# The row-max broadcast issued ahead of the next piece's scores on TensorE, in a fused perceiver layer

## The edit

On TensorE, the broadcast of the row maxima of piece t-1 is issued ahead of the scores of piece t. Before, it was issued behind them. Nothing else is moved, and no instruction is added or removed. The urgent steps keep their order; where the scores are issued late in the step, the broadcast keeps its place among the other matmuls.

```diff
@@ -1555,6 +1555,8 @@
                     average(tail, 0)
                 if not wide or urgent:
                     values(1)
+                if last is not None and not urgent:
+                    row_max(last)
                 if now is not None and early(t):
                     scores(now)
                 if urgent:
@@ -1567,8 +1569,6 @@
                     row_max(last)
                     sort_features(feats)
                 else:
-                    if last is not None:
-                        row_max(last)
                     if tail == B:
                         average(tail, 0)
                     if wide:
```

## The computation

```python
def _get_graph_features(feats, inds_list, perm, W_lin, b_lin, k=K):   # K = 10, N = 512, C = 32
    ...
    x16 = x.astype(jnp.float16).astype(jnp.float32)
    qh = x16.reshape(B * N, k, nheads, headdim)
    scores = jnp.einsum('bihd,bjhd->bhij', qh, qh) / np.float32(np.sqrt(headdim))
    attn = jax.nn.softmax(scores, axis=-1)
    out = jnp.einsum('bhij,bjhd->bihd', attn, qh).reshape(B * N, k, total)
    fused = out @ W_lin.T + b_lin
    return fused.reshape(B, N, k, 64)
...
h1 = jnp.einsum('oc,bnkc->bonk', W_conv1, g1)
h1 = _lrelu(_instance_norm(h1, (2, 3)))
feats1 = h1.max(axis=-1)
# the same once more for g2, h2, feats2; then
f3 = jnp.concatenate([feats, feats1, feats2], axis=1)
h3 = jnp.einsum('oc,bcn->bon', W_conv3, f3)
return _lrelu(_instance_norm(h3, (2,)))
```

## Where the time went without the edit

| quantity | value |
|---|---|
| median of 3 runs | 337.28 us (336.12 to 341.42) |
| the profiled execution: its own time | 339.92 us |
| the profiled execution: its span | 338.0 us |
| PE (matmul) busy | 238.5 us, 71% |
| PEld (weight load) busy | 139.2 us, 41% |
| DVE busy | 242.8 us, 72% |
| ACT busy | 109.2 us, 32% |
| POOL busy | 73.7 us, 22% |
| mean granted TensorE clock | 0.861 of full speed |

### Profiler output for the unedited kernel

One profiled execution on the slowest core, in us unless ns is written; L12 is line 12 of the kernel. 1 busy time (PEld: TensorE's weight loads), 2 busy tenths in 40 slices (PEclk: granted clock), 3 DMA queues, 4 the chain that ended last, 5 costly groups with the idle time before them and its releaser, 6 DMA issues. The chain is left out here.

```text
span 338.0 us, 8454 instructions
## 1 busy us (share of the span) xinstructions
PE 238.5 (71%) x3499; PEld 139.2 (41%) x3499; DVE 242.8 (72%) x681; ACT 109.2 (32%) x207; POOL 73.7 (22%) x67
## 2 busy tenths in 40 slices
PE   2101778187678886976898978999987895199671
PEld 2100327133445443743445654755643621065440
DVE  5888996958837789576897669798898662547143
ACT  7300355334244453264543245424433000000100
POOL 6000860631124320124410124321010000100000
PEclk9999999789679997697998597999999555569977
DMA  6700000263007430004530058640610074000000
GB/s 190 281 0 0 0 1 4 25 70 32 3 11 79 46 41 2 4 2 43 57 32 3 2 202 248 65 46 2 222 82 2 3 197 106 0 0 2 0 2 16
DMA packets 74786, 17.92 MB, mean 53 GB/s; under 512 B 72774, under 2 KB 73094, under 8 KB 73980
## 3 DMA queue, kind: packets, MB, share of 16 engines
q1 hardware_dynamic: 74076, 13.77, 22.0%
q10 hardware_dynamic: 672, 3.60, 2.9%
HBM read 12.69 MB, written 0.13 MB: 38 GB/s over the span
## 5 line engine op out<-in xcount | busy, mean ns | idle before, releaser
L1470 PE MATMUL v_ps<-qc,wv 128*128 128x512 f16 (+2 forms) x216 | 56.0, 391 | 5.4 <-DVE vt L983 4.2
L983 DVE STREAM_TRANSPOSE vt<-v_ps 128x512 f32<-128x512 f32 (+2 forms) x72 | 44.2, 643 | 8.7 <-PE v_ps L1470 8.0
L1496 PEld LDWEIGHTS z_ps<-px,vt 128*32 128x32 f32 (+1 forms) x1376 | 33.4, 135 | 26.1 <-issue 24.8
L1496 PE MATMUL z_ps<-px,vt 128*32 128x30 f32 (+1 forms) x1376 | 38.8, 219 | 4.4 <-ACT gc L597 2.0
L499 POOL TENSOR_TENSOR md<-mx,cst 128x440 f32<-128x440 f32 (+1 forms) x16 | 19.1, 1197 | 92.2 <-DVE mx L996 92.2
L398 POOL TENSOR_TENSOR qc<-fs,f 128x1320 f16<-128x1320 f32 (+1 forms) x12 | 30.0, 2500 | 33.7 <-DVE qc L1012 27.0
L641 ACT ACTIVATE px<-pn,cst 128x440 f32<-128x440 f32 (+1 forms) x48 | 27.9, 649 | 22.0 <-DVE pn L1036 22.0
L1470 PEld LDWEIGHTS v_ps<-qc,wv 128*128 128x128 bf16 x216 | 18.7, 103 | 25.0 <-issue 6.6
L1434 PE MATMUL s_ps<-qc,qbd 128*128 128x30 f16 x688 | 19.8, 176 | 9.8 <-DVE qbd L1026 7.0
L1434 PEld LDWEIGHTS s_ps<-qc,qbd 128*128 128x128 f16 x688 | 19.1, 96 | 15.7 <-issue 15.2
L994 DVE SCALAR_TENSOR_TENSOR sc<-s_ps,cst,sc 128x440 f32<-128x440 f32 (+1 forms) x32 | 21.1, 660 | 4.6 <-ACT sc L615 3.7
(11 more groups left out here) (278 smaller groups left out, 392.5 us busy)
## 6 DMA issues: line engine op xcount, KB each, us to landing
qbd<-qc SPq DMA_DIRECT2D x36, 88.0 KB, 3.9
gate_sb<-in_gate SPq DMA_DIRECT2D x1, 2496.0 KB, 9.2
qbd<-in_up SPq DMA_DIRECT2D x1, 2496.0 KB, 9.2
oh<-in_fuse ACTq DMA_DIRECT2D x1, 1792.0 KB, 7.2
qbd<-qc SPq DMA_DIRECT2D x16, 80.0 KB, 3.3
oh<-in_moe ACTq DMA_DIRECT2D x1, 1024.0 KB, 9.7
vt<-in_ffn2a SPq DMA_DIRECT2D x1, 1024.0 KB, 5.0
vt<-in_ffn2a SPq DMA_DIRECT2D x1, 896.0 KB, 9.6
```

The lines of the kernel that those rows point to most:

```text
L983: v.transpose(view(vt, 0, P, at, [[oc, n], [1, SLOT]]), v_ps[:, (c % 2) * 512:(c % 2) * 512 + n * SLOT]).then_inc(vt_ready, 1)
L1470: last = mm(v_ps[:, (c % 2) * 512:(c % 2) * 512 + n * SLOT], wv[:, w:w + P], qc[:, o:o + n * SLOT], start=part == 0, stop=part == 2)
L1496: last = mm(z_ps[p0:p0 + oc, o:o + PB * K], w, px[:, a:a + PB * K], start=True, stop=True)
```

## Expected

The prediction took the pipeline steps to be bound by nearly full VectorE, in wide steps by TensorE. Six steps at about 1.2 us (7.2 us) plus 0.5 us made 7.7 us, less a little: 344.6 us, range 341 to 348.5.

## On the chip

Change in run time: +2.9%.

| | before | after |
|---|---|---|
| median of the runs | 337.03 us | 347.24 us |
| the profiled execution, span | 338.0 us | 344.4 us |
| DVE busy, share | 242.8 us, 72% | 241.8 us, 70% |
| PE busy, share | 238.5 us, 71% | 237.8 us, 69% |
| mean granted clock | 0.861 | 0.853 |

The ratio of the times is 1.0287, with a 95% interval of 1.0204 to 1.037: the change makes the kernel slower by about 10 us. The medians are over four runs each, of which one on either side was slow, while every ratio in this text is of the fast runs alone. No engine has more work; they stand idle longer.

What follows compares the result with a forecast made beforehand.

Steps and rivals of the forecast that it cites:

- a wait that the new order opens on TensorE: In early-score steps TensorE idles while GpSimd makes md (1.26 us); the broadcast keeps its time, the scores come behind it.
- six steps (1, 2, 5, 6, 9 and 10): Pipeline steps where the scores wait for the maxima; about 1.2 us each, 7.2 us together.
- a part of step 13: Wide step at 217.72 us: scores start about 0.7 us after the maxima, part of md's time still waited for, about 0.5 us.
- steps 3, 4, 14 and 15: Two narrow steps, the wide step at 228.01 us and the last step: md is ready early, the swap costs nothing.
- VectorE's wait for the third values: Third values, behind the scores, come some 1.2 us later; VectorE, otherwise nearly full, waits that much longer.
- the step that was read for it: Step at 115 us: scores fill md's time, broadcast starts at 116.81, VectorE waits only 0.21 us for third values.
- The part of the path over ScalarE: ScalarE takes the new scores ahead of the exponentials, so row sums are late by about as much, some 1.2 us.
- a little for slack in later steps: An unsized deduction from the 7.7 us sum, for waits that later steps absorb.
- an earlier subtraction: Part of the opposing case: steps with md early gain from subtracting earlier; no size of its own.
- the other side: Opposing case: more slack, above all around one-hot and feature stages; three or four steps pay; 341 us, within 2%, chance 0.42.

## Review

### Why the prediction was right

The prediction said slower, 344.6 us, by a wait that the new order opens on TensorE in the steps where it gets to the matmuls before GpSimd is done. Slower it was, by 2.87% (2.04 to 3.7%), 347.24 us at the median; the forecast was 2.6 us short.

**Main cause, shown.** The broadcast of the row maxima needs a product md that takes GpSimd 1.26 us from the maxima on. In the old order TensorE made the next piece's scores in that time (1.25 us), as these need only the maxima. In the new order it stands idle, and the scores and all behind them come later. With the new order kept and only the wait for md taken away (the broadcast reads the maxima of the piece before), the kernel took 333.78 us, not 347.24 us; with the same broadcast in the old order it took 334.83 us. So the wait, and not the order as such, is the cost. Its size by the trace: TensorE's waits for md go from 4.2 us in two waits to 13.7 us in eight. The six new ones are 1.82, 1.95, 1.60, 1.95, 1.70 and 0.61 us, in steps 2, 5, 6, 9, 10 and 13. A seventh, 1.39 us in step 1, the profile puts down to VectorE, but it too is gone where the wait for md is taken away. These seven make 11.0 us, and the 2.8 us that the scores waited for the maxima before are gone, so TensorE stands 8.2 us longer at this place.

**Which steps pay.** The prediction counted six steps (1, 2, 5, 6, 9 and 10), from the six waits of the scores for the maxima, and a part of step 13; steps 3, 4, 14 and 15 were to be free. With the swap in those four alone the kernel took 336.0 us against 337.74 us, ratio 0.9959 (0.9906 to 1.0012): free. With it in steps 1 and 2 alone it was 1.0103 times as long, in 5, 6, 9, 10 and 13 alone 1.0162 times. The two together make 1.027, against 1.0287 for the whole. Step 13 was put at 0.5 us: TensorE waits 0.61 us there, but the row sums come only 0.2 us later than before.

**What a step costs.** It was put at 1.2 us, the scores' duration, through VectorE's wait for the third values. In the step that was read for it VectorE's wait went from 0.21 to 1.31 us, 1.1 us more, and steps 5, 6 and 9 cost 1.0 to 1.1 us each by the starts of the row sums; in the run with the swap in steps 5, 6, 9, 10 and 13 alone they cost 1.5, 1.7 and 1.0 us. So the term was right in these steps, if a little low in some executions. In all VectorE's waits for values grew from 8.0 to 16.6 us, but this sum is not the loss: 2.6 us of the growth stands in steps 3 and 4, where the third values also come behind the scores and VectorE waits about 1 us longer for them, while the row sums lag only 0.35 us more over both.

**The term that was left out.** The sum took durations from stretches at the full clock. In the changed kernel the wait of 1.70 us in step 10 is followed by values at the lower clock:

```profile
180.55 1.00 PE L1443 MATMUL mt_ps<-md,cst 128*128 128x440 f32 x2 [1.70 <-POOL md L499]
...
181.39 1.31 PE L1434 MATMUL s_ps<-qc,qbd 128*128 128x30 f16 x44
...
182.54 2.72 PE L1470 MATMUL v_ps<-qc,wv 128*128 128x512 f16 x6
...
184.12 0.72 DVE L983 STREAM_TRANSPOSE vt<-v_ps 128x512 f32<-128x512 f32 x1 [2.06 <-PE v_ps L1470]
```

The kernel before, the same group:

```profile
172.42 1.46 PE L1470 MATMUL v_ps<-qc,wv 128*128 128x512 f16 x6
```

The windows over these groups, of after and of before (granted clock is the third number from the end):

```profile
183.00:185.00 2.00, 2.00 (x6) 0.53 (x4) 0.72 (x1) 0.37 (x1) 0.00 (x0) 0.50 0.00 0
```

```profile
173.00:175.00 2.00, 2.00 (x26) 0.83 (x24) 1.71 (x4) 0.00 (x0) 0.00 (x0) 1.00 0.00 0
```

The granted clock is 0.50 (1.2 GHz) where it was 1.00 (2.4 GHz), and the six matmuls take 2.72 us instead of 1.46. The run with the swap in steps 5, 6, 9, 10 and 13 alone shows the same 2.72 us in step 10, as does the run with ScalarE's order changed; in the five profiled runs without a wait there they took 1.46 us. Step 10 added 2.5 us to the lag, 1.3 us more than it was put at, and the six matmuls alone take 1.26 us longer. The length of one wait does not decide it: in step 5 the wait was 1.95 us, and the granted clock from the row sums of step 4 to those of step 6 was 1.00. The Trainium skill, "TensorE: Matmul & The Clock Gate", section "What's actually happening", says that the array gets half or all of its pulses according to how busy it has lately been. The two levels in these windows, 0.50 and 1.00, agree with that.

The larger part of the excess in the trace is in steps 1 and 2, 4.6 us where 2.4 were reckoned. The lower clock has a share there too: the broadcast of step 1 took 1.81 us, in the kernel before 0.98 us. With the swap in these two steps alone it took 0.98 us behind the same idle time, but the row sums of step 2 took 1.83 us instead of 1.01, and the trace was 2.3 us behind there. All three traces with the wait in these steps have such a group, and none of the four with the old order there has one above 1.16 us. So the lower clock goes with the wait, but where it falls changes from one execution to the next, and it has no fixed price. That the wait brings it is argued from these traces, not shown by a run of its own. The timed runs are too few to size it: steps 1 and 2 alone cost 3.5 us (1.2 to 5.7) where 2.4 were reckoned, steps 5, 6, 9, 10 and 13 alone 5.5 us (2.8 to 8.2) where 5.3 were.

The part of the path over ScalarE, which takes the new scores ahead of the old exponentials, was named in the prediction but not priced by itself. With that order turned the changed kernel took 343.26 us (1.0098 to 1.0277 times before), the unturned one is at 1.0204 to 1.037. From the row sums of step 4 to those of step 6 and of step 8 to step 10 the turned one took 39.1 us and the unturned one 38.4 us, so this order costs nothing in steps 5, 6, 9 and 10. In steps 1 and 2 its share stays open.

**What was to come back.** The prediction took off a little for slack in later steps, and named slack and an earlier subtraction as the way to end within 2%. Over steps 11 and 12 the lag shrinks by 1.6 us (11.33 to 9.73). How much of this is slack is open, as the same two steps took 35.3 to 36.5 us in the four profiled runs with the old order in step 10, 34.8 to 34.9 us in the three with the wait there, and 34.8 us also with the new order and no wait for md, where nothing was to be given back. The earlier subtraction gave 0.2 us in step 4: 7.22 us between the row sums instead of 7.40, and the run with the swap in steps 3, 4, 14 and 15 alone shows 7.21. That is far too little for the 341 us of the other side. The 3.5 us by which the two profiled executions close up after the last row sums are no slack but clock, 0.62 in the one of before and 0.74 in the one of after: from there to the end before took 84.4 us and after 80.9 us, and the old order with the earlier maxima in the broadcast, which had 0.74 there as well, took 81.0 us.

### What to carry to other kernels

When two groups on one engine hang on the same result and one of them needs a further step on another engine, issue the one that can start at once first: it hides the other's step. Whether a swap costs is read step by step, from what the first group waited for and from when the second one's input was ready. Where the engine arrives late anyway the order is free: four of the eleven steps here. Each engine follows its own instruction stream and only semaphores tie them, as the Trainium skill puts it in "Trainium Architecture — The Big Picture", section "Inside one NeuronCore"; the trace agrees, as the scores of step 5, whose maxima were there at 120.44 us, started only at 122.67 us, behind a broadcast that waited for GpSimd.

### What the runs showed of the hardware

- TensorE's granted clock was at its lower level behind a wait of 1.70 us in step 10 (0.50 instead of 1.00; six matmuls took 2.72 us instead of 1.46). The three profiled runs with a wait there (1.70, 1.70 and 2.35 us) all show it. Behind a wait of 1.95 us in step 5 it stayed at 1.00.
- The same broadcast behind the same idle time (1.39 and 1.38 us) took 1.81 us in one execution and 0.98 us in another. A single trace can be off by 2 us over two such steps, so small terms are better taken from the timed runs.
- From the last row sums to the end of the span the eight profiled executions fall on two values, whatever the order: 84.4 to 84.5 us in three, with a granted clock of 0.63 in the first 30 us, and 80.8 to 81.2 us in five, with 0.73 to 0.74.
